# Attention exponentials without a wait for ScalarE's preceding instruction

## The edit

`op` gets a switch that leaves out the wait on the engine's own semaphore, and the exponentials of attention use it. They still wait for their scores and for their output buffer, and still count up the semaphore. All other operations are as they were.

```diff
-    def op(self, stream, fn, sem=None, n=1):
+    def op(self, stream, fn, sem=None, n=1, after_own=True):
         ch = self.AUTO_CHAIN.get(stream)
         if ch is not None:
-            self.wait(stream, ch, self.semv[ch])
+            if after_own:
+                self.wait(stream, ch, self.semv[ch])
...
                     exp_done[kc] = tr.op(
                         "act", lambda e, kc=kc, esb=esb: e.activation(
-                            es_sb[esb][:], ps_s[kc % 2][:], AF.Exp, scale=SCALE))
+                            es_sb[esb][:], ps_s[kc % 2][:], AF.Exp, scale=SCALE),
+                        after_own=False)
```

## The computation

```python
# x: (8, 4096, 1024); 16 heads of 64
q, k, v = split(x @ Wq + bq), split(x @ Wk + bk), split(x @ Wv + bv)
pattern = einsum('bhid,bhjd->bhij', k, q) / 8
prob = softmax(pattern, axis=-2)
out = einsum('bhis,bhid->bhsd', prob, v)
x = layernorm(x + concat(out) @ Wo + bo)
x = layernorm(x + gelu(x @ w1 + b1) @ w2 + b2)
```

## Where the time went without the edit

| | |
|---|---|
| time, median of 3 | 4673.96 us (4670.48 to 4757.03) |
| span of the profiled execution, slowest core | 4677.1 us (cores 4651.0 to 4677.1) |
| busy PE / ACT / DVE | 77% / 49% / 33% |
| exponentials (L809) | 2048, 2097.4 us busy, 1024 ns each |
| 880 to 980 us, no pieces of other work | PE 78.72 us, ACT 85.83 us busy; granted clock 1.00 |
| 1180 to 1280 us, with such pieces | PE 89.93 us, ACT 56.70 us busy; granted clock 0.95 |

### One profiled run, no edit

How to read it: one execution, slowest core, us unless ns; L and a number is a source line. 1 busy time by engine, 2 the same in 40 slices (tenths; PEclk the granted TensorE clock), 3 DMA queues, 4 the chain that set the end, 5 groups by cost and what they waited for, 6 DMA issues and landing times.

```text
span 4677.1 us, 57655 instructions; the slowest of 8 cores (4651.0 to 4677.1 us)
## 1 busy us (share of the span) xinstructions
PE 3609.9 (77%) x19264; PEld 1206.8 (26%) x19264; DVE 1538.1 (33%) x2006; ACT 2269.7 (49%) x2127; POOL 193.6 (4%) x344
## 2 busy tenths in 40 slices
PE   5355697777987788778887888788878887888766
PEld 2122232221322222222222222222222222222222
DVE  2233442114223422343233323332424232424243
ACT  0000003885557655755566556665566556555610
POOL 0001100000000000000000000000000000000000
PEclk9677798998999899989998999999999999999977
DMA  8765513112431234123412342223232322332243
GB/s 161 179 160 136 151 59 104 55 55 84 97 95 72 89 82 111 59 84 95 111 64 84 89 108 73 84 82 91 85 96 77 90 85 89 90 84 82 57 88 77
DMA packets 746247, 433.76 MB, mean 93 GB/s; under 512 B 679269, under 2 KB 695781, under 8 KB 728553
## 3 DMA queue, kind: packets, MB, share of 16 engines
q1 hardware_dynamic: 706714, 237.12, 20.6%
q0 software_dynamic: 39248, 192.96, 13.9%
HBM read 377.59 MB, written 77.59 MB: 97 GB/s over the span
## 4 chain that ended last, share of the span: by engine, by line
PE 58%; ACT 14%; DVE 12%; DMA 9%; issue 6%; POOL 1%; DVEq 0%; ACTq 0%; SPq 0%; POOLq 0%
ACT es_sb L809 11%; PE ps_o L819 11%; PE ps_s L796 9%; PE ps_d L831 6%; PE ps_w L665 5%; PE ps_g L709 5%; PE ps_w L709 5%; PE ps_g L665 5%; PE psq L316 3%; PE psq L420 2%; ACT h_sb L683 2%; PE psv L343 2%; DMA wcast<-w 2%; DVE r_sb L862 2%; DVE sq_sb L592 2%
## 5 line engine op out<-in xcount | busy, mean ns | idle before, releaser
L809 ACT ACTIVATE es_sb<-ps_s 128x1024 bf16<-128x1024 f32 x2048 | 2097.4, 1024 | 1310.8 <-PE ps_s L796 1155.0
L819 PE MATMUL ps_o<-es_sb,v_sb 128*64 128x512 bf16 x4096 | 856.2, 408 | 380.5 <-ACT es_sb L809 322.0
L796 PE MATMUL ps_s<-q_sb,k_sb 64*128 64x512 bf16 x4096 | 816.5, 401 | 105.2 <-DMA q_sb<-q_scr 84.7
L831 PE MATMUL ps_d<-es_sb,ones 128*64 128x512 bf16 x4096 | 836.6, 391 | 0.0
L819 PEld LDWEIGHTS ps_o<-es_sb,v_sb 128*64 128x64 bf16 x4096 | 257.7, 107 | 1030.5 <-issue 1027.7
L796 PEld LDWEIGHTS ps_s<-q_sb,k_sb 64*128 64x128 bf16 x4096 | 192.9, 93 | 967.1 <-issue 967.1
L809 ACT ACT_TABLE_LOAD x15 | 19.2, 1283 | 799.0 <-PE ps_s L796 798.4
L860 DVE COPY dD_sb<-ps_d 128x512 f32<-128x512 f32 x64 | 44.3, 692 | 853.1 <-PE ps_d L831 850.9
L709 PE MATMUL ps_w<-h_sb,w_sb 128*128 128x512 bf16 x1024 | 261.1, 406 | 77.2 <-ACT h_sb L683 77.2
L665 PE MATMUL ps_w<-h1b_sb,w_sb 128*128 128x512 bf16 x1024 | 265.5, 406 | 59.5 <-DVE h1b_sb L599 51.7
L831 PEld LDWEIGHTS ps_d<-es_sb,ones 128*64 128x64 bf16 x4096 | 258.2, 111 | 2.9
(11 more groups left out here) (93 smaller groups left out, 2411.7 us busy)
## 6 DMA issues: line engine op xcount, KB each, us to landing
k_sb<-k_scr POOLq DMA_DIRECT2D x64, 1024.0 KB, 5.2
v_sb<-v_scr POOLq DMA_DIRECT2D x64, 1024.0 KB, 7.3
w_sb<-w_scr SPq DMA_DIRECT2D x256, 256.0 KB, 3.2
w_sb<-w_scr SPq DMA_DIRECT2D x128, 512.0 KB, 4.6
xnat<-x SPq DMA_DIRECT2D x8, 2048.0 KB, 10.6
xt_f<-xtf_b SPq DMA_DIRECT2D x64, 256.0 KB, 2.2
w_scr<-wcast SPq DMA_DIRECT2D x64, 256.0 KB, 3.7
wo_sb<-wo_scr SPq DMA_DIRECT2D x64, 256.0 KB, 3.8
```

The lines of the kernel that those rows point to most:

```text
L796: fn = lambda e, p=p, b=b, kc=kc, hh=hh: e.matmul(ps_s[kc % 2][:, hh * 512:(hh + 1) * 512], k_sb[b][hh * 64:(hh + 1) * 64, kc * 128:(kc + ...
L809: "act", lambda e, kc=kc, esb=esb: e.activation(es_sb[esb][:], ps_s[kc % 2][:], AF.Exp, scale=SCALE))
L819: tr.op("pe", lambda e, b=b, kc=kc, esb=esb, hh=hh: e.matmul(ps_o[hh * 64:(hh + 1) * 64, :], v_sb[b][:, kc * 128 + hh * 64: kc * 128 + (hh ...
L831: fn = lambda e, kc=kc, esb=esb, hh=hh: e.matmul(ps_d[hh * 64:(hh + 1) * 64, :], ones64[:], es_sb[esb][:, hh * 512:(hh + 1) * 512], start= ...
```

## Timing with the edit

Run time went down by 0.78%.

The kernel is faster by 0.8%: the ratio of after to before is 0.9922, with a 95% interval of 0.9896 to 0.9948. Of 4672 us that is 36 us, between 24 and 49. The executions that the ratio rests on took 4628.05 and 4641.43 us; others, of both kernels, in which one die was granted a lower clock, are left out.

A forecast was written before the change was run, and what follows sets the result against it. The prediction took a two-step circle through ScalarE and TensorE to bound attention steps without other work between them. About 1,000 steps at 0.03 us each save 30 us, so 4674 becomes about 4645 us, range 4612 to 4670 us.

The forecast's parts named there:

- a circle through both engines over two steps: Attention loop without other work between steps: matmuls 0.94, wait 0.16, exponential 1.02, wait 0.15, together 2.27 us for two steps.
- the 0.16 would be 0.10: Between scores and exponential: without the own wait 0.06 us less, circle 2.21 us, 0.03 us less a step.
- The near tie of two limits: Start of an exponential: the own wait alone would allow it 0.10 us after its predecessor's end, almost the same pace.
- about 1,000 of 2048 steps: Steps without feed-forward pieces between them: about 1,000 at 0.03 us each, a gain of 30 us.
- would add little, since the scores come no earlier: Start of an exponential before its predecessor has drained: little gain claimed, no size given.
- The prediction's own division: TensorE idle ahead of value matmuls: 322.0 us less about 110 for GELUs, at 0.17 to 0.21 us each, about 1,000 steps.
- What gained nothing: Steps with feed-forward pieces on TensorE: it has no gap, ScalarE waits 1.44 us per two steps, no gain.
- The danger that the prediction named: TensorE's clock at 0.95 in the quicker stretches: matmuls up to 50 us longer in all, time about 4692 us.

## Review

### Why the prediction was right

**What bounded the loop.** The prediction took the attention loop, where nothing else stands between its steps, for a circle through both engines over two steps: 0.94 us of matmuls, 0.16 until the exponential starts, 1.02 for it, 0.15 until TensorE goes on, 2.27 us together. That held. It said that without the own wait, the one for ScalarE's own preceding instruction, the 0.16 would be 0.10 and the circle 2.21 us. In the trace after, 2.21 us pass from one exponential to the next but one (median 2.214; 2.270 before).

**The main cause is the instruction, not the dependency.** The wait for the scores came true last, and the own wait stood behind it, so its 0.06 us lay in the circle whether or not there was anything left to wait for. With the wait kept in its place but aimed at an exponential that had long ended, the circle was again 2.27 us and a pair of heads took 37.72 us, against 36.57 without the wait and 37.93 before. The kernel was at 0.9978 of the time before (0.9945 to 1.0011), where the change reached 0.9922 (0.9896 to 0.9948). These two intervals touch, so it is the lengths of the pairs that decide between them. With two such waits the circle was 2.33 us, the pair 38.61 us and the kernel 0.56% slower than before. Each wait instruction behind the last condition costs the same. Where the scores came last in every kernel, at the turn from one pair of heads to the next, 2.27 us passed between exponentials before, 2.21 without the own wait, and 2.215 with the own wait kept but put ahead of the wait for the scores.

**The near tie of two limits.** The prediction said that the own wait by itself allowed almost the same pace. With the own wait moved to the front, so that two instructions followed the predecessor's end, a step took 1.22 us instead of 1.135 and the kernel was 1.5% slower. So the order was not a free choice: moving the wait shortens one path and lengthens the other, and only leaving it out shortens both.

**How much a step gains, and how many gain.** The prediction put the gain at about 1,000 of 2048 steps, those without pieces of the feed-forward between them, at 0.03 us each: 30 us. Measured were 36 us (24 to 49), of which 35 in the attention loop. The sum came out near in part by luck, because one factor was too small and the other too large. Where no pieces stood between, a pair of 32 steps became 1.36 us shorter in chunk 0, which is 0.042 us a step. At that rate 35 us are about 830 steps (an estimate), and in the trace before, TensorE sat idle for 0.1 to 0.25 us ahead of the value matmuls in 810 steps (slowest core).

The 1.36 us of a pair have three parts:

- The shorter circle, 16 rounds of 0.056 us: about 0.9 us. This is the whole of the predicted mechanism.
- The overlap: 0.2 us. The prediction said that an earlier start "would add little, since the scores come no earlier". But the first two exponentials of a pair find both scores ready, so the second starts 0.92 us after the first instead of 1.12, and that lead is kept through the pair. With the wait aimed at an older exponential, which gives the overlap without the shorter circle, a pair gained just these 0.2 us.
- One long step: 0.28 us. In every pair of chunk 0 of the kernel before, ScalarE's sequencer paused once for 0.32 us instead of 0.04 between the wait for the scores and the own wait. The pauses come 128 instructions of this queue apart, and 128 were exactly one pair's worth. With three instructions a step instead of four it moves from step to step, and in the kernel after only 8 of 48 pairs show it. The prediction did not have this term, and why the queue pauses stays open. With the wait for the output buffer left out instead, also three instructions a step, the circle stayed at 2.27 us and yet 29 of 48 pairs were 0.28 us shorter.

So the term that was sized too small is the gain of a step, 0.03 us for 0.042. The steps were fewer than the 1,000 named: 22 pairs, 704 steps, have no pieces at all, and the others that gain lie in the pairs where the pieces run out. The prediction's own division, 322 less 110 us of idle time by 0.17 to 0.21 us a step, even gives 1,010 to 1,250.

Back-to-back activations overlap by about 93 ns according to the Trainium skill, "ScalarE: Activation LUTs", section "What ACT_TABLE_LOAD costs" ("Back-to-back ACTIVATEs overlap by ≈ 93 ns"). This case's trace agrees: two exponentials of 1.02 us took 1.94 together once their scores were there and no wait stood for the predecessor's end, and 2.14 with that wait.

**What gained nothing.** As forecast, pairs with pieces of the feed-forward at every second step stayed where they were (fourth pair of chunks 1 to 7: 75.67 us before and 75.71 after, means of the eight cores). TensorE is the one without a gap there, and ScalarE waits for it.

**The clock.** The danger that the prediction named was a granted clock of 0.95 for TensorE all through the quicker stretches. It did not come: between 880 and 980 us the clock was 1.00 before and after. Its price was also worked out too high: 0.05 us in each of about 500 pairs of steps are 25 us, not 50, which would have left the time near 4669 us and not 4692. What the traces do show is a short fall at the turn between two pairs of heads, in 3 of the 48 compared pairs of chunk 0 before and in 6 after; each of these pairs took about 1 us longer. In the slowest core after, value matmuls had waited 1.27 us for a copy of VectorE and began again at 806.5 us, and from 807 to 809 us the granted clock was 0.50, the lower of its two levels (1.2 GHz). So few cases don't show that the change made it more frequent.

### What to carry to other kernels

When an instruction has several waits, look in the chain at what its queue does after the last condition has come true: every wait behind it costs its issue time, here 0.06 us, even with nothing to wait for, while waits ahead of it did not lengthen the circle. Even they were not quite free here, since each counts towards the 128 instructions after which the queue paused. One median round is not the whole loop either: compare the rows of a whole pair, since one irregular step made a fifth of the gain of a pair. Multiply by the rounds of the circle and only by those stretches in which no other engine is the limit. And before a wait is moved rather than removed, measure the path that it moves onto, since two limits may nearly tie.

### What the runs showed of the hardware

A wait instruction on ScalarE's queue whose condition already held took 0.06 us (0.02 for itself and 0.04 to the next), the same with one or with two in a row. Where it is seen, in chunk 0 of all six kernels traced, a pause of 0.32 us instead of 0.04 stood in this queue at places that were 128 instructions or a multiple of that apart. At the turn between two pairs TensorE's granted clock fell to 0.50 in 6 of 48 pairs of the kernel after and in 3 of 48 before, though TensorE waits there in every pair; a pair with such a fall took about 1 us longer. Two exponentials of 128x1024 without a wait between them started 0.92 us apart, although each lasted 1.02 us, so the last 0.10 us of an activation do not keep the next from starting. With the wait for the first one's end between them they started 1.12 us apart, 0.10 us after that end.
